# A fused attention, feed-forward and cross-attention kernel: the order of work in the attention rounds and in their fill

**Profiler page.** One profiled execution on the slowest core, in us unless ns is written; L12 is line 12 of the kernel. 1 busy time (PEld: TensorE's weight loads), 2 busy tenths in 40 slices (PEclk: granted clock), 3 DMA queues, 4 the chain that ended last, 5 costly groups with the idle time before them and its releaser, 6 DMA issues.

```text
span 343.1 us, 7018 instructions; the slowest of 8 cores (338.4 to 343.1 us)
## 1 busy us (share of the span) xinstructions
PE 285.5 (83%) x2240; PEld 196.5 (57%) x2240; DVE 179.3 (52%) x512; ACT 187.1 (55%) x581; POOL 122.7 (36%) x318
## 2 busy tenths in 40 slices
PE   0186588987788778877989888999999999999995
PEld 0144353554454445544545556878877777877673
DVE  3422555556464455555676434323366666665673
ACT  7013446655565346545656743132687777777771
POOL 1772132255633554346445347603221330221100
PEclk9998669999999899999999999999999999999999
DMA  6903554544543234323343000000000000000000
GB/s 113 260 14 76 124 125 85 114 103 97 119 97 69 53 65 78 59 43 63 78 84 69 12 2 0 8 0 2 2 0 2 11 11 2 12 11 2 10 12 20
DMA packets 28004, 18.08 MB, mean 53 GB/s; under 512 B 2912, under 2 KB 26336, under 8 KB 27968
## 3 DMA queue, kind: packets, MB, share of 16 engines
q1 hardware_dynamic: 27824, 17.15, 23.4%
q10 hardware_dynamic: 144, 0.49, 0.6%
HBM read 6.16 MB, written 0.66 MB: 20 GB/s over the span
## 4 chain that ended last, share of the span: by engine, by line
PE 64%; POOL 11%; DVE 5%; SPq 4%; issue 4%; ACT 2%; DMA 2%; POOLq 0%; DVEq 0%; ACTq 0%
PE bank L717 5%; PE bank L679 5%; PE bank L1423 5%; PE bank L690 5%; PE bank L1420 5%; PE bank L1436 4%; PE bank L655 4%; PE bank L1022 3%; PE bank L1473 3%; DVE negmax_a L561 3%; PE bank L706 2%; PE bank L1395 2%; POOL h_a L230 2%; POOL xg_a L225 2%; SPq L356 2%
## 5 line engine op out<-in xcount | busy, mean ns | idle before, releaser
L561 DVE TENSOR_REDUCE negmax_a<-bank 128x4 f32<-128x512 f32 (+1 forms) x80 | 53.5, 671 | 34.6 <-PE bank L690 33.4
L486 ACT ACTIVATE turned_a<-bank 128x512 fp32r<-128x512 f32 (+1 forms) x48 | 25.1, 526 | 60.4 <-PE bank L679 58.5
L494 ACT ACTIVATE pT_a<-bank 128x512 f32<-128x512 f32 (+1 forms) x80 | 47.5, 596 | 12.2 <-PE bank L706 12.1
L1208 ACT ACTIVATE p_l<-bank,negmax_l 128x116 f32<-128x116 f32 (+1 forms) x128 | 44.7, 355 | 7.7 <-DVE negmax_l L1274 6.6
L690 PE MATMUL bank<-kB_a,turned_a 128*128 128x512 f32 x80 | 41.2, 519 | 0.0
L1274 DVE TENSOR_REDUCE negmax_l<-bank 96x2 f32<-96x256 f32 (+1 forms) x64 | 26.3, 410 | 28.4 <-PE bank L1420 15.4
L717 PE MATMUL bank<-pT_a,vpad_a 128*32 128x128 f32 (+1 forms) x640 | 33.7, 288 | 0.0
L706 PE MATMUL bank<-qB_a,turned_a 128*128 128x512 f32 (+1 forms) x80 | 29.9, 406 | 2.0 <-DMA qB_a<-mT_a 2.0
L640 PE MATMUL bank<-ident,h_a 128*128 128x128 f32 x16 | 5.6, 352 | 28.3 <-POOL hs_a L236 28.2
L679 PE MATMUL bank<-ident,qs_a 128*128 128x128 f32 x80 | 16.8, 312 | 11.9 <-DVE ks_a L552 11.6
L717 PEld LDWEIGHTS bank<-pT_a,vpad_a 128*32 128x32 f32 (+1 forms) x640 | 12.9, 108 | 22.7 <-issue 18.9
(11 more groups left out here) (181 smaller groups left out, 681.9 us busy)
## 6 DMA issues: line engine op xcount, KB each, us to landing
kB_a<-turned_a SPq DMA_DIRECT2D x64, 80.0 KB, 2.3
qB_a<-turned_a SPq DMA_DIRECT2D x64, 80.0 KB, 2.2
last_pack_sb<-in_last_pack SPq DMA_DIRECT2D x4, 340.0 KB, 3.9
ff_pack_sb<-in_ff_pack SPq DMA_DIRECT2D x4, 320.0 KB, 3.8
VEC<-in_vectors SPq DMA_DIRECT2D x1, 640.0 KB, 13.5
out<-yt_l SPq DMA_DIRECT2D x8, 80.0 KB, 1.6
qB_a<-mT_a SPq DMA_DIRECT2D x32, 10.0 KB
self_pack_sb<-in_self_pack ACTq DMA_DIRECT2D x1, 480.0 KB, 6.6
```

Of the source, the lines that this page charges most:

```text
L486: act.activation(blocks.turned[:, j % T_BUFS, a:b, :], bank[:, 0:128 * (b - a)].rearrange("p (g n) -> p g n", n=N), ACT.Copy).then_inc(tur ...
L494: act.activation(pT[0:keys(j), n % RING, :], T[n % 2][0:keys(j), :], ACT.Exp, scale=scale).then_inc(p_ready, 1)
L561: dve.tensor_reduce(negmax[:, j % 2, 4 * g:4 * g + 4], src, AX.X, ALU.max, negate=True).then_inc(s_reduced, 1)
L1208: last = act.activation(p[0:rows, u, c, at:at + cols], S[c % 2][0:rows, at:at + cols], ACT.Exp, bias=negmax[0:rows, m:m + 1], accum_out=su ...
```

**Timings so far.**

| what | value |
|---|---|
| time, median of 3 runs | 346.61 us (346.54 to 348.76) |
| profiled execution, its own time | 345.84 us |
| its span in the profile, slowest core | 343.1 us (cores 338.4 to 343.1) |
| TensorE matmul busy | 285.5 us (83%) |
| TensorE weight load busy | 196.5 us (57%) |
| ScalarE / VectorE / GpSimd busy | 187.1 / 179.3 / 122.7 us |
| chain that ended last | PE 64%, POOL 11%, DVE 5%, sync queue 4% |
| granted TensorE clock, mean of each core | 0.963 to 0.976 |

**Task.**

```
x: (64, 128, 160)   ctx: (64, 120, 96)
h = layernorm(x);  x = attention(h, h, 20 heads of 8) @ o1 + b + x      # "self", jobs j = 0..7
h = layernorm(x);  x = attention(h, ctx, 20 heads of 8) @ o2 + b + x    # "cross", jobs j = 8..15
h = layernorm(x);  a, g = split(h @ ff_w1 + b1);  x = (a * gelu(g)) @ ff_w2 + b2 + x
# second block, 8 heads of 20; enc = ctx[:, :116], ca = ctx[:, 116:]
hs  = mha(x @ Wq, enc @ Wk, enc @ Wv)
q1  = (ca^T @ Wq_ca)[rows picked by a fixed list];  c = mha(q1, x, x)
out = (hs + mha(c @ Wq, ca @ Wk_ca, ca @ Wv_ca)) @ Wout + b_out + x
```

**Patch.** The diff moves steps in the engines' lists and one load between queues; the arithmetic stays the same.

- Start: the first part of the self-attention weights is issued from the sync queue, after the first part of x and the first norm's vectors, in place of ScalarE's queue.
- GpSimd: `midway` runs last in a round, except in rounds 12 to 15, where it still comes right after `split_max`.
- TensorE: both remaining parts of `turn_stack` come ahead of `turn_h` and `project` in the fill. In the steady rounds `project` moves ahead of the third scores, and the last turned scores follow them.
- For jobs 0 and 1, the second part of the stack is transposed into a bank of the scores instead of the bank that the first part uses.
- ScalarE and VectorE: high halves come ahead of the last exponential, and low halves move from the start of the next round (after the fifth maximum) to the end of this one (ahead of it). Residual and renormalisation steps move as shown.

```diff
--- before.py
+++ after.py
@@ -155,6 +155,7 @@
     def sync(sp):
         load_x(sp, 0)
         load_vectors(sp, 0, 2, M.norm1_loaded)
+        M.self_w.load(sp, d, 0)
         load_x(sp, 1)
         M.self_w.load(sp, d, 1)
         load_vectors(sp, 2, len(VECTORS), M.vectors_loaded)
@@ -438,7 +439,7 @@
 
         def order(i, at):
             at(split_max, i)
-            if i < J:
+            if J - LOOKAHEAD <= i < J:
                 midway(i)
             for j in projected(i):
                 if j >= 2:
@@ -446,7 +447,7 @@
             at(place_v, i)
             at(add_bias, i + 4)
             at(deviate, i - 3)
-            if i >= J:
+            if not J - LOOKAHEAD <= i < J:
                 midway(i)
             if i == -2:
                 pool.memset(blocks.qB[:, 1, :, :, :].bitcast(F32), 0.0).then_inc(qB_blank[1], 1)
@@ -482,7 +483,7 @@
             if j >= T_BUFS:
                 act.wait_ge(t_done, 5 * (j - T_BUFS + 1))
             a, b = TURN_PARTS[part]
-            bank = (TURN, TURN, TURN2)[part]
+            bank = (TURN, S[j] if j < 2 else TURN, TURN2)[part]
             act.activation(blocks.turned[:, j % T_BUFS, a:b, :], bank[:, 0:128 * (b - a)].rearrange("p (g n) -> p g n", n=N),
                            ACT.Copy).then_inc(turned_copied, 1)
 
@@ -515,8 +516,8 @@
             at(copy_turned, i + 3, 1)
             at(exps, i - 1, 3)
             at(copy_turned, i + 3, 2)
+            at(high_halves, i + 4)
             at(exps, i - 1, 4)
-            at(high_halves, i + 4)
             midway(i, 0)
             at(copy_aT, i - 2)
 
@@ -599,24 +600,24 @@
 
         def order(i, at):
             at(reduce_max, i, 4)
-            at(low_halves, i + 3)
             at(copy_max, i)
             midway(i, 0)
             at(divide, i - 2)
             at(reduce_max, i + 1, 0)
-            at(residual, i - 3)
             for j in projected(i):
                 at(copy_hT, j)
                 if j == 0:
                     split_weights(0)
             midway(i, 1)
+            at(residual, i - 3)
             at(reduce_max, i + 1, 1)
             at(renormalise, i - 3, 0)
+            at(renormalise, i - 3, 1)
             at(reduce_max, i + 1, 2)
-            at(renormalise, i - 3, 1)
             midway(i, 2)
+            at(renormalise, i - 3, 2)
             at(reduce_max, i + 1, 3)
-            at(renormalise, i - 3, 2)
+            at(low_halves, i + 4)
             if i == 1:
                 split_weights(1)
 
@@ -633,8 +634,8 @@
             if j >= 4:
                 pe.wait_ge(mT_ready, j - 3)
                 pe.wait_ge(turned_copied, 3 * (j - 1))
-            elif j == 3:
-                pe.wait_ge(turned_copied, 3)
+            elif j >= 2:
+                pe.wait_ge(turned_copied, 3 * (j - 1))
             if j >= 1:
                 pe.wait_ge(hT_ready, 2 * j)
             pe.transpose(TURN2[:, 256:384], norm.h[:, u, 0:D0], M.ident[:, :])
@@ -667,13 +668,14 @@
                 if j >= 6:
                     pe.wait_ge(aT_ready, j - 5)
             elif part == 1:
-                pe.wait_ge(turned_copied, 3 * j + 1)
+                if j >= 2:
+                    pe.wait_ge(turned_copied, 3 * j + 1)
             elif j + 1 < J:
-                pe.wait_ge(hT_ready, 2 * (j + 2) if j > 2 else min(6 + 2 * j, 8))
+                pe.wait_ge(hT_ready, 2 * (j + 2))
             else:
                 pe.wait_ge(mT_ready, j - 2)
             a, b = TURN_PARTS[part]
-            bank = (TURN, TURN, TURN2)[part]
+            bank = (TURN, S[j] if j < 2 else TURN, TURN2)[part]
             for n in range(a, b):
                 src, g = (qs, n) if n < GROUPS else (ks, n - GROUPS)
                 last = pe.transpose(bank[:, 128 * (n - a):128 * (n - a) + 128], src[:, 128 * g:128 * g + 128].bitcast(F32),
@@ -757,27 +759,25 @@
             at(scores, i + 1, 0)
             at(scores_turned, i - 1, 2)
             at(project_out, i - 3)
-            early = i < 0
-            if not early:
+            if i >= 0:
                 at(turn_h, i + 4)
             midway(pe, i, 1)
+            at(weighted, i - 1, 0)
             at(scores, i + 1, 1)
             at(scores_turned, i - 1, 3)
-            at(weighted, i - 1, 0)
-            for j in projected(i) if early else ():
-                at(turn_h, j)
+            at(turn_stack, i + 3, 1)
+            at(weighted, i - 1, 1)
+            at(turn_stack, i + 3, 2)
+            for j in projected(i):
+                if i < 0:
+                    at(turn_h, j)
                 at(project, j)
-            at(turn_stack, i + 3, 1)
+            midway(pe, i, 2)
             at(scores, i + 1, 2)
             at(scores_turned, i - 1, 4)
-            at(weighted, i - 1, 1)
-            at(turn_stack, i + 3, 2)
-            midway(pe, i, 2)
             at(weighted, i - 1, 2)
-            if not early:
-                at(project, i + 4)
+            at(turn_a, i - 2)
             at(scores, i + 1, 3)
-            at(turn_a, i - 2)
             at(weighted, i - 1, 3)
             at(scores, i + 1, 4)
             midway(pe, i, 3)
@@ -1673,8 +1673,6 @@
 
         @block.scalar
         def _(act):
-            M.self_w.load(act, d, 0)
-
             def midway(i, point):
                 if point == 0 and i == J + 1:
                     M.load_table(act, ACT.Gelu)
```

**Forecast.** TensorE was taken to set the pace in steady rounds. Of 20.4 us of its waits, 6 us would return, leaving 14; with 4 from the fill, 346.6 - 14 - 4 = 328.6 us, forecast as 330, within 325 to 336.

**After the run.** Faster: a run takes 5.2% less time than it did.

| what | before | after |
|---|---|---|
| time of each run | 346.61, 346.54, 348.76, 346.02 us | 328.42, 329.35, 346.92, 347.48 us |
| ratio, 95% interval | 1 | 0.9478 (0.9406 to 0.9551) |
| span of the profiled execution, slowest core | 343.1 us | 326.7 us |
| mean span of its eight cores | 341.5 us | 325.1 us |
| granted TensorE clock of the cores | 0.963 to 0.976 | 0.978 to 0.989 |

In two of the four runs after, some cores had a lower clock throughout (0.895 to 0.912; all four cores of one die in one run, two cores in the other); the ratio and all that follows leave such runs out, and the time after is taken as 328.9 us, the mean of the two others.

The account below looks back on a forecast made before the run.

Parts of the forecast that it names:

- its sum: Whole kernel: 346.6 - 14 (steady rounds) - 4 (fill) = 328.6 us, forecast as 330 us.
- most of each wait would go: Steady rounds, TensorE's transpose of the normalised job waiting for GpSimd: nearly all of 15.3 us in ten rounds goes.
- the low halves' wait of 0.42 us a round would be gained: Steady rounds, first part of the stack waiting for the low halves: the 5.1 us in eleven rounds should go.
- this new wait: Steady rounds: TensorE reaches the transpose sooner, low halves delay the fifth maximum; 0.5 us in about 12 rounds, 6 us.
- The fill, with the stacks transposed ahead of the projections, taken as 4 us: Fill: each of two turns loses a projection at the slow clock, 4 us gained.
- the moved load of the first weights matters little: Start: little effect, as VectorE takes statistics of x's second part ahead of the copies the first projection needs.
- the queue that carries the maxima might bind more often: Shorter steady rounds: this queue, already waited for three times, may bind more; allowed for in forecasting 330 over 328.6 us.

**Why the prediction was right, and where its sum was not.**

The change took the kernel from 346.6 to 328.9 us, a ratio of 0.948; the forecast was 330 us, within 325 to 336.

**The main cause** is GpSimd's order. Before, GpSimd split a slice of the feed-forward weights for 1.87 us between the maxima and the normalisation, and TensorE stood idle 1.74 us in each of eight rounds until the normalised job came. One such wait, and the clock over these rounds, in the kernel before:

```profile
82.73 0.33 PE L640 MATMUL bank<-ident,h_a 128*128 128x128 f32 x1 [1.74 <-POOL hs_a L236]
...
107.00:119.00 12.00, 9.84 (x82) 5.89 (x84) 5.91 (x17) 6.01 (x14) 5.93 (x17) 0.89 0.30 59
```

The second line is a window of 12 us; 0.89 is the granted clock. With only this slice (and eight small copies, 1.25 us in all, that stand at the same place in round 3) moved to the end of the round, and everything else as before, the kernel took 327.8 us: 18.7 us of gain, as much as the whole change brings (17.7 us). In the kernel after with only this order put back, it took 352 to 355 us.

**That most of each wait would go:** right. A round without a clock dip fell from 10.73 to 8.87 us with that edit alone, 8 x 1.86 = 14.9 us, and the 1.09 us before the transpose in round 3 (behind the copies) went too.

**What the prediction left out was the clock.** It took a wait to cost its own length. Before, the granted clock was 0.94 to 0.98 of full from 78 to 166 us, and fell behind the idle gap in 16 of the 64 rounds of the eight cores; such a round took 12.1 us where the others took 10.7, so at two of them a core they cost 2.8 us. With the 14.9 and the 1.1 us above this makes 18.8 us, and 18.7 was measured with GpSimd's order changed alone. After, the clock was 1.00 in these rounds on all cores and no round was long. With the gap stretched to 2.11 us, 34 of 64 rounds were long and the kernel was slower than before the change. TensorE's clock has two levels, 1.2 and 2.4 GHz; a mean of 0.86 over a round is a part of it at the lower one. The Trainium skill, TensorE: Matmul & The Clock Gate, section "HAM oscillation — how this bites in real kernels", tells of a kernel in which a recurring wait brings the clock down again and again, so that its cost is paid each time. The traces agree that a recurring wait does this, but not that it is paid each time: before, the clock fell behind 16 of 64 gaps. With the 2.11 us gaps, the projection behind one took 1.08 us when the clock fell and 0.73 when it did not.

**That the low halves' wait of 0.42 us a round would be gained:** the step that failed, though its loss was partly counted elsewhere. The wait did go, but the low halves now stand ahead of the fifth maximum on VectorE, 0.47 us, and GpSimd's chain starts from that maximum. The prediction put this new wait at 0.5 us a round, and 0.23 + 0.27 us of idle time was measured (0.39 + 0.35 us by the starts of TensorE's instructions), so that size was about right. But by its terms the trade nearly cancels (5.1 us gained, 6 us lost), and it is a clear loss: a round is 9.11 us after, and 8.86 us with the low halves alone put back behind the fifth maximum, and rounds 0 to 4 take 37.8 us for 36.1. That kernel took 324.9 us, 4.0 us less than the change. With all of the steady order but GpSimd's put back it took 321.1 to 323.3 us.

**The fill, with the stacks transposed ahead of the projections, taken as 4 us:** right within what can be told. The first split of maxima came 3.2 us sooner in the mean of the cores, and with the fill's order put back the kernel took 335.2 us, 6.3 us more, of which the profiled executions show 3.7 us. Between the two kernels that have GpSimd's new order and the steady order of before, the one with the new fill and start took 5.4 us less.

**That the moved load of the first weights matters little:** right. With the load moved and the fill's order put back, the first split of maxima came at 40.5 us, where the two kernels with the load at its old place have 40.0 and 40.4. The first part of x was used from 3.52 us in place of 7.70, but TensorE's first projection started at 15.81 in place of 16.12, since VectorE takes the statistics of the second part of x first (12.38 us for 12.68) and the copies behind them. The Trainium skill, Trainium Kernel Development and Optimization, section "Key Constraints", says that loads issued from several queues share the same DMA engines, and that only the time of issuing is saved. The trace agrees as far as it goes: with the weights issued from a second queue at the same time, the first 160 KB of x landed in 6.9 us, and issued ahead of them in one queue in 2.3 us.

**That the queue that carries the maxima might bind more often:** it did not. TensorE waited for it twice, 0.9 us in all, against three times and 2.0 us before.

So the sum came to 328.6 us, close to the 328.9 measured, and part of that closeness is luck, for terms that it left out offset each other: a clock term of 2.8 us of gain was missing, while rounds 0 to 4 lost 1.0 us and the stages behind the rounds 1.5 us, of which the prediction had nothing. The loss in rounds 0 to 4 goes with the low halves, as said above. Of the later stages the traces show a part: after the change three of the eight cores have a stretch of 10 us with a clock of 0.83, 20 to 30 us behind their last split of maxima, and take 178.3 us from round 12 to the end, where the other five take 177.3. Before, no core has such a stretch, and the mean is 176.2. Why even the five are longer was not tried.

By times of whole kernels the change comes apart so: GpSimd's order took 346.5 us to 327.8, the new fill and start took that to 322.4, and the rest of the steady order brought it back up to 328.9.

**What to carry to other kernels.**

When an engine that isn't the bottleneck hands over work once a round, put what somebody waits for first in its list, and what nobody needs soon last: eight slices of 1.87 us and one of 1.25 cost 18.7 us there, and TensorE waited for none of them at the end of the round. Removing one wait by moving its producer ahead of another hand-over needs both prices: the low halves' wait of 0.41 us was cheaper than the two of 0.23 and 0.27 us that replaced it, and the round grew by 0.25 us, more than these idle times show. When a recurring gap of TensorE is priced, read the granted clock behind it as well, since the gap may cost more than its length; and change one engine's order at a time, as here two lines brought as much as the whole change and one moved line took 4.0 us away.

**What the runs showed of the hardware.**

A gap of 2.1 us a round made the granted clock fall in 34 of 64 rounds, and gaps of 1.74 to 1.76 us in 16 and 20 of 64, each fall costing 1.4 us (12.14 for 10.73 before, clock 0.86) to 2.8 us (13.74 for 10.9 with the longer gaps, clock 0.75). I had expected the gap of 1.7 us to cost itself alone. The same rounds with waits of at most 0.43 us showed none in 320 rounds of five kernels. The gap alone doesn't decide it: in the execution with the 2.1 us gaps the clock also fell in rounds 1 and 2 of some cores, behind waits of 0.5 to 1.0 us with which it stayed at 1.00 after the change.
